# Output projection of differential attention issued tile by tile, on eight cores

## Chip, cores and metric

One Trainium2 chip, all eight cores. Every core runs the same program on its own sequence of the batch (8 sequences of 512 tokens, width 256). The metric is the device time in microseconds of the slowest core.

## What is computed

The reference is one layer. Cut to what matters here:

```python
Q, K, V = (proj(Wq), proj(Wk), proj(Wv))            # 16 heads, 2 x 16 wide; V 32 wide
A1 = where(causal, Q1 @ K1.T * scaling, -inf)       # two score matrices per head
A2 = where(causal, Q2 @ K2.T * scaling, -inf)
attn = softmax(A1) - lam * softmax(A2)
O = attn @ V
rms = sqrt(mean(O * O, axis=-1) + EPS)              # per head and query
O = O / rms * rms_scale * (1.0 - LAMBDA_INIT)
x = layernorm(X + Oc @ Wo.T)
# then a soft mixture of 8 experts:
logits = rmsnorm(x) @ rmsnorm(slot_embeds)          # dispatch and combine by softmax
out = layernorm(x + combine @ experts(dispatch.T @ rmsnorm(x)))
```

## The kernel before

**Tiling.** A core has N = 512 tokens in NT = 4 tiles of 128 and 16 heads in HG = 4 groups of GH = 4. Scores are computed per head in five units (L505 to L525), the exponential is taken by ScalarE (L759), the probabilities are transposed by TensorE in three units per head (`T`, L537) and copied out of PSUM by ScalarE or VectorE (`TE`, L767, L986). For one group of four heads the products with V add up in the one PSUM bank 7, `o_bank`, transposed: 128 rows are 4 heads of 32, columns are the 512 queries (`PW`, `PV`, L558).

**The order of the work** is one list, `ORDER`, written out by `attention_order` (L96): entries are (kind, a, b). Each engine walks the whole list and executes the entries that concern it, in that order; semaphores keep the engines together. The main part of the list comes from due times; the end, after the last scores, is written by hand and is what is changed. There `a` and `b` are heads 14 and 15, `p` and `q` are groups 2 and 3. In words:

- `CR`, `CW`, `CD` (L990, L995, L1001 on VectorE, L859 on GpSimd): reciprocal, weight, and scaling of the second softmax of a head. VectorE scales tiles 3 and 2 (512 and 384 wide), GpSimd tiles 0 and 1. GpSimd then forms `eps_sum` of the group.
- `OC` (L1005, VectorE): copies the group's O from bank 7 to `o_sb`. `OS` (L773, ScalarE): squares it from `o_sb` into `o_sq`; it waits for `OC`. `MS` (L570, TensorE): the mean of the squares of each head, per tile a product with the 128x4 `head_mean`.
- `MR` (L1010, VectorE): mean square plus eps terms; for groups 0 to 2 GpSimd then takes the power -1/2 (L889), for group 3 ScalarE takes the root (L780) and VectorE the reciprocal (L1019). `SQ` (L777) loads ScalarE's table for the root ahead of time.
- `RW` (L1024, VectorE): widens the factors to 32 columns per head, `inv_wide`. `RT` (L577, TensorE): transposes them, four 128x128. `RX` (L1029, VectorE): multiplies `o_sb` with them into `on`.
- `WR` (L585, TensorE): writes the residual x of a tile to PSUM bank 0, 1, 2 or 3. `WO` (L593, TensorE): adds the output projection to it. (`WO`, group, half) is two products in a row, tiles 0 and 1 or tiles 2 and 3; those of the last group set `wo_ready` per tile.

```python
for qt in range(2 * b, 2 * b + 2):
    last = mm(psum[:, qt, 0:D], on[:, a, P * qt:P * qt + P], w_o[:, a, :],
              start=False, stop=a == HG - 1)
```

**Banks.** `MISC_BANK` (L131) gives each of QK, V, SN, MS and RT a PSUM bank; after the first `PW` it is bank 6, and each of them waits until the previous user of its bank was read. `MS` and `RT` of the last group are put in bank 7 (L134).

**After the list** TensorE transposes the normalized x, tile by tile (L611). Ahead of the tile, and once behind all, it computes `FILLERS[qt]` products of the identity with itself that nobody reads (L605); they keep the engine going while it waits. VectorE takes the mean and variance of each tile of x1 from PSUM as it is ready (bn_stats L1046, bn_aggr L1055), bounds (L1049) and centres it (L1051), GpSimd takes a power per tile (L894), ScalarE scales tiles 0 and 1 (L785), VectorE tiles 2 and 3 (L1059). ScalarE splits the transposed x into a rounded part (`xn_t_hi`, L788), VectorE takes the rest (L1071), and the logits of the experts follow (L628).

Of the kernel before, what the change touches and what calls it, by code (L numbers as in the profile page):

```python
# [23 lines left out]
ACT = mybir.ActivationFunctionType  # L24
AX = mybir.AxisListType

NB, N, D = 8, 512, 256
# [3 lines left out]
P = 128  # L31
NT, DC, HG, HC = N // P, D // P, HD // P, HID // P
# [57 lines left out]

FILLERS = (5, 2, 3, 0, 5)


def attention_order():  # L96
    first, second = ([(kind, hg, b) for b in range(2) for kind in ("Q0", "Q1", "Q2", "QK", "QH", "QL")] for hg in range(2))
    order = first + [("SS", 0, 0)] + second + [(kind, j, 0) for j in range(NT) for kind in ("V", "VE")]
    order += [("NS", 0, 0)] + [(kind, n // 2, n % 2) for n in range(SN_PIECES) for kind in ("SN", "SE")]
    steps = [(at, (kind, a, b)) for kind, a, b, at in OTHER_STEPS]  # L100
    steps += [(NU * (H // 2 + 2 * n + k) + 3.4, (kind, n, 0)) for n in range(SN_PIECES) for k, kind in enumerate(("NH", "NL"))]
    steps += [(NU * h + at, (kind, h, b)) for h in range(H) for kind, b, at in HEAD_STEPS]
    steps += [(first + at, (kind, hg, b)) for (hg, b), first in QK_FROM.items() for kind, at in QK_STEPS]
    steps += [(NU * GH * hg + at, (kind, hg, b)) for hg in range(HG - 2) for kind, b, at in GROUP_STEPS]
    steps += [(at, (kind, HG - 2, b)) for kind, b, at in LATE_PV]
    steps.sort(key=lambda x: x[0])

    scores = [("S", h, u) for h in range(H) for u in range(NU)]
    order += scores[:S_AHEAD]
    for n, (_, h, u) in enumerate(scores):  # L110
        order += scores[n + S_AHEAD:n + S_AHEAD + 1] + [("E", h, u)] + [step for at, step in steps if n <= at < n + 1]

    a, b, p, q = H - 2, H - 1, HG - 2, HG - 1
    assert set(step for at, step in steps if at >= NU * H) == {
        (kind, h, u) for h in (a, b) for u in range(NTU) for kind in ("T", "TE")} | {
        (kind, b, 0) for kind in ("CR", "CW", "CD")}
    return order + [
        ("WR", 0, 0), ("WR", 1, 0), ("CR", b, 0), ("T", a, 0), ("CW", b, 0), ("T", a, 1), ("OC", p, 0), ("TE", a, 0),
        ("CD", b, 0), ("TE", a, 1), ("T", a, 2), ("TE", a, 2), ("OS", p, 0), ("WR", 2, 0), ("T", b, 0), ("MS", p, 0),
        ("MR", p, 0), ("T", b, 1), ("TE", b, 0), ("TE", b, 1), ("T", b, 2), ("PW", q, 0), ("PV", q, 0), ("TE", b, 2),  # L120
        ("SQ", 0, 0), ("PV", q, 1), ("PV", q, 3), ("PV", q, 2), ("WR", 3, 0), ("WO", 0, 0), ("OC", q, 0), ("OS", q, 0),
        ("RW", p, 0), ("MS", q, 0), ("RT", p, 0), ("MR", q, 0), ("WO", 0, 1), ("RX", p, 0), ("RW", q, 0), ("RT", q, 0),
        ("WO", 1, 0), ("WO", 1, 1), ("RX", q, 0), ("WO", p, 0), ("WO", p, 1), ("WO", q, 0), ("WO", q, 1)]


ORDER = attention_order()
MISC = [x for x in ORDER if x[0] in ("QK", "V", "SN", "MS", "RT")]
# [2 lines left out]
N_EARLY, N_BOTH = (sum(x in MISC for x in ORDER[:ORDER.index(x)]) for x in (("S", 0, 0), ("PW", 0, 0)))  # L130
MISC_BANK = [BANKS[n % (4 if n < N_EARLY else 2 if n < N_BOTH else 1)] for n in range(len(MISC))]  # L131

for step in ("MS", "RT"):
    MISC_BANK[MISC.index((step, HG - 1, 0))] = BANKS[1]  # L134


def t_reader(h, u):
# [6 lines left out]
def layer(nc, t, out):  # L144
    ctx = ExitStack()
    with ctx:
# [258 lines left out]
        with nc.Block() as block:  # L405
# [62 lines left out]
            def _(pe):  # L468
                mm = nc.tensor.matmul

                for kind, a, b in ORDER:
# [52 lines left out]
                    elif kind == "T":  # L524
                        n = t_seq(a, b)  # L525
                        if n >= 2:
                            pe.wait_ge(*trans_read(n - 2))
                        else:
                            pe.wait_ge(*misc_read_early(4 + n))
                        if b == 0:  # L530
                            pe.wait_ge(scaled, a + 1)
                            pe.wait_ge(scaled_p, a + 1)
                        blocks = [(j, col, qt) for j, col in T_UNITS[b] for qt in range(j, NT)]
                        for j, col, qt in blocks:
                            for branch in range(2):

                                last = mm(t_bank(n)[:, col + P * (qt - j):col + P * (qt - j) + P],  # L537
                                          prob[a % P_SLOTS][:, branch, P_COL[qt] + P * j:P_COL[qt] + P * j + P],
                                          ident[:], start=branch == 0 and (j, col, qt) == blocks[0], stop=branch == 1,
                                          is_transpose=True, skip_group_check=True)  # L540
                        last.then_inc(trans_ready, 1)
                    elif kind in ("PW", "PV"):

                        unit = next(u for u in range(NTU) if any(j == b for j, _ in T_UNITS[u]))
                        for k in range(2):
                            pe.wait_ge(*trans_read(t_seq(GH * a + GH - 1, unit) - k))
                        if kind == "PW":

                            if a:
                                pe.wait_ge(o_copied, a)  # L550
                            else:
                                pe.wait_ge(*misc_read_early(7))

                        cut = N // 2 if b == PV_ORDER[0] else P * b
                        begin, end = (0, cut) if kind == "PW" else (cut, N)
                        for k in range(GH):
                            h = GH * a + k
                            last = mm(o_bank[DV * k:DV * k + DV, begin:end], v_sb[:, b, DV * h:DV * h + DV],  # L558
                                      attn_t[h % AT_SLOTS][:, T_COL[b] + begin - P * b:T_COL[b] + end - P * b],
                                      start=kind == "PW", stop=b == PV_ORDER[-1],  # L560
                                      skip_group_check=True)
                        if b == PV_ORDER[-1]:
                            last.then_inc(o_ready, 1)
                    elif kind == "MS":

                        pe.wait_ge(o_squared, a + 1)
                        if a == 0:
                            pe.wait_ge(late_in, 16 * 5)
                        for qt in range(NT):
                            last = mm(misc_bank(n)[:, GH * qt:GH * qt + GH],  # L570
                                      o_sq[a % 2][:, P * qt:P * qt + P], head_mean[:], start=True, stop=True)
                        last.then_inc(misc_ready, 1)
                    elif kind == "RT":

                        pe.wait_ge(wide_ready, a + 1)
                        for qt in range(NT):
                            last = nc.tensor.transpose(  # L577
                                misc_bank(n)[:, P * qt:P * qt + P],
                                inv_wide[:, GH * qt:GH * qt + GH, :].rearrange("p h d -> p (h d)"), ident[:])
                        last.then_inc(misc_ready, 1)  # L580
                    elif kind == "WR":

                        pe.wait_ge(exp_done, NU * H - S_BANKS + a + 1)
                        pe.wait_ge(late_in, 16 * 5)
                        mm(psum[:, a, 0:D], ident[:], x_res[:, a, :], start=True, stop=False)  # L585
                    elif kind == "WO":

                        if (a, b) == (0, 0):
                            pe.wait_ge(wo_scaled, 1)

                        pe.wait_ge(*misc_read(misc("RT", a, 0)))
                        for qt in range(2 * b, 2 * b + 2):
                            last = mm(psum[:, qt, 0:D], on[:, a, P * qt:P * qt + P], w_o[:, a, :],  # L593
                                      start=False, stop=a == HG - 1)
                            if a == HG - 1:
                                last.then_inc(wo_ready, 1)


                for c in range(DC):
# [126 lines left out]
            def _(act):  # L726
# [4 lines left out]
                for kind, a, b in ORDER:  # L731
# [35 lines left out]
                        ac(attn_t[a % AT_SLOTS][:, T_AT[b]:T_AT[b] + T_SIZE[b]], t_bank(n)[:, 0:T_SIZE[b]],  # L767
                           ACT.Copy).then_inc(trans_free[n % 2], 1)
                    elif kind == "OS":
                        act.wait_ge(o_copied, a + 1)  # L770
                        if a >= 2:
                            act.wait_ge(misc_ready, misc("MS", a - 2, 0) + 1)
                        ac(o_sq[a % 2][:], o_sb[a % 2][:], ACT.Square).then_inc(o_squared, 1)  # L773
                    elif kind == "SQ":

                        act.wait_ge(consts_ready, 1)
# [143 lines left out]
            def _(dve):  # L920
# [9 lines left out]
                for kind, a, b in ORDER:  # L930
# [71 lines left out]
                        last.then_inc(scaled, 1)  # L1002
                    elif kind == "OC":
                        dve.wait_ge(o_ready, a + 1)
                        v.tensor_copy(o_sb[a % 2][:], o_bank).then_inc(o_copied, 1)  # L1005
                    elif kind == "MR":
                        m = misc("MS", a, b)
# [189 lines left out]
```

## Time and profile before

| | before |
|---|---|
| median of 3 runs | 259.85 us (259.51 to 260.2) |
| the profiled execution's own time | 259.53 us |
| its span, on its slowest core (6) | 257.6 us |
| spans of the eight cores | 254.8 to 257.6 us |
| busy share of TensorE (matmul), VectorE, ScalarE, GpSimd | 87%, 77%, 61%, 29% |
| mean granted TensorE clock, cores | 0.963 to 0.973 |

Times within a trace are microseconds from the start of the span of core 6. A row of the timeline reads: start, duration, engine, line, operation, output and inputs, shapes, how many instructions are merged in it, and in brackets how long the engine stood idle before it and what ended that. PE is TensorE's matmul, PEld its weight load, DVE VectorE, ACT ScalarE, POOL GpSimd. One product in full fp32 leaves two records, a transpose one. Matmuls are pipelined and their ends are modelled, so their starts are the firmer number.

### The profile page before, as it was taken

To read this page: it belongs to the slowest core of one execution; us is meant where nothing else is said; L and a number is where in the kernel's file an instruction comes from. 1 tells how busy PE (TensorE), PEld (TensorE's weight loads), DVE (VectorE), ACT (ScalarE), POOL (GpSimd) and SP (SyncE) were. 2 spreads that over 40 slices of the span, in tenths; PEclk is the share of its full clock that TensorE was granted. 3 is DMA by queue.
4 is the path that set the end of the run, shared out by engine and by line. 5 is a ranking of instruction groups with operands and counts; after the bars stand their busy time and mean duration, and the time that the engine had idled before them with its cause. 6 is when DMAs were issued, how large, how long until landed. Compare 5 with 4: busy or idle time off the path is not lost.

```text
span 257.6 us, 4450 instructions; the slowest of 8 cores (254.8 to 257.6 us)
## 1 busy us (share of the span) xinstructions
PE 224.1 (87%) x1590; PEld 185.3 (72%) x1590; DVE 197.8 (77%) x410; ACT 157.9 (61%) x446; POOL 74.6 (29%) x97
## 2 busy tenths in 40 slices
PE   0498494999879999899999999998997999999990
PEld 0383173777657777677797787777897999899990
DVE  2043637588889999999872379875899999999954
ACT  1010467687889998899784027866566498885100
POOL 5006300111211355741844054000000048193003
PEclk9999778699999999999999999999999999999997
DMA  6959859995781740000079940000089797000002
GB/s 104 371 147 220 179 197 178 269 391 193 183 180 66 166 82 4 0 4 0 4 234 299 291 156 1 0 3 0 3 247 296 215 305 245 0 0 3 0 1 81
DMA packets 10966, 34.27 MB, mean 133 GB/s; under 512 B 1600, under 2 KB 2624, under 8 KB 8640
## 3 DMA queue, kind: packets, MB, share of 16 engines
q1 hardware_dynamic: 10080, 31.17, 43.4%
q10 hardware_dynamic: 864, 2.82, 3.6%
q8 instruction: 12, 0.20, 0.3%
q14 instruction: 10, 0.08, 0.1%
HBM read 29.26 MB, written 4.72 MB: 132 GB/s over the span
## 4 chain that ended last, share of the span: by engine, by line
PE 39%; DVE 37%; DMA 12%; ACT 5%; issue 4%; POOL 2%; POOLq 0%; DVEq 0%; ACTq 0%
DMA qk_scr<-stage 8%; DVE neg_max L980 7%; PE psum L537 6%; DVE w_lo L1106 5%; PE psum L485 4%; DMA w_qk<-in_w_qk 4%; PE psum L512 3%; DVE h_hi L1098 3%; DVE max_run L1110 3%; DVE prob L1001 3%; PE psum L558 3%; DVE h_lo L1099 3%; PE psum L593 2%; DVE logits L1129 2%; DVE attn_t L986 1%
## 5 line engine op out<-in xcount | busy, mean ns | idle before, releaser
L759 ACT ACTIVATE prob<-psum,neg_max 128x512 f32<-128x512 f32 (+3 forms) x128 | 65.8, 536 | 8.8 <-DVE neg_max L980 8.4
L980 DVE TENSOR_REDUCE neg_max<-psum 128x1 f32<-128x384 f32 (+1 forms) x96 | 43.3, 498 | 6.4 <-PE psum L522 5.5
L512 PE MATMUL psum<-k_stack,q_stack 128*128 128x512 f32 (+3 forms) x128 | 41.1, 390 | 7.1 <-ACT prob L759 7.0
L537 PE MATMUL psum<-ident,prob 128*128 128x128 f32 x320 | 42.6, 273 | 0.8 <-POOL prob L859 0.8
L537 PEld LDWEIGHTS psum<-ident,prob 128*128 128x128 f32 x320 | 35.9, 142 | 1.8 <-issue 1.0
L512 PEld LDWEIGHTS psum<-k_stack,q_stack 128*128 128x128 f32 x128 | 22.1, 198 | 18.2 <-ACT prob L759 13.6
L859 POOL TENSOR_TENSOR prob<-prob,weight 128x128 f32<-128x128 f32 (+1 forms) x32 | 15.8, 514 | 66.3 <-DVE weight L995 66.0
L675 PE MATMUL psum<-slots_t,w 128*128 128x128 f32 x256 | 30.0, 275 | 0.9 <-ACT slots_t L803 0.9
L675 PEld LDWEIGHTS psum<-slots_t,w 128*128 128x128 f32 x256 | 29.3, 192 | 1.2 <-issue 1.1
L485 PE MATMUL psum<-x_t,w_qk 128*128 128x256 f32 x64 | 21.4, 465 | 9.8 <-DMA w_qk<-in_w_qk 9.8
L759 ACT ACTIVATION_READ_ACCUMULATOR prob<-psum,neg_max 128x1 f32 x128 | 27.4, 214 | 0.0
L485 PEld LDWEIGHTS psum<-x_t,w_qk 128*128 128x128 f32 x64 | 13.9, 242 | 11.4 <-DMA w_qk<-in_w_qk 9.8
L831 ACT ACTIVATE w_hi<-w 128x1024 fp32r<-128x1024 f32 x16 | 16.1, 1057 | 9.6 <-PE psum L688 7.4
L1106 DVE TENSOR_TENSOR w_lo<-w,w_hi 128x1024 fp32r<-128x1024 f32 x16 | 21.4, 1380 | 0.2 <-ACT w_hi L831 0.2
L522 PE MATMUL psum<-mask_b,ident_b 128*128 128x256 bf16 (+1 forms) x80 | 21.5, 269 | 0.0
L813 ACT ACTIVATE h_sb<-psum,b_sb 128x128 f32<-128x128 f32 x64 | 17.9, 373 | 5.6 <-PE psum L675 5.5
L767 ACT ACTIVATE attn_t<-psum 128x512 f32<-128x512 f32 (+1 forms) x33 | 16.6, 505 | 5.2 <-PE psum L537 5.2
L686 PE MATMUL psum<-w_hi,h_hi 128*128 128x256 f32 x64 | 18.7, 293 | 0.7 <-DVE h_lo L1099 0.5
L1001 DVE TENSOR_SCALAR prob<-prob,weight 128x512 f32<-128x512 f32 (+1 forms) x32 | 18.9, 629 | 0.0
L742 ACT ACTIVATE stage<-psum 128x512 fp32r<-128x512 f32 x8 | 4.8, 595 | 21.8 <-PE psum L485 12.3
L687 PE MATMUL psum<-w_lo,h_hi 128*128 128x256 f32 x64 | 18.1, 282 | 0.0
L688 PE MATMUL psum<-w_hi,h_lo 128*128 128x256 f32 x64 | 18.1, 282 | 0.0
(141 smaller groups left out, 461.1 us busy)
## 6 DMA issues: line engine op xcount, KB each, us to landing
w<-in_w SPq DMA_DIRECT2D x16, 1024.0 KB, 9.0
qk_scr<-stage SPq DMA_DIRECT2D x16, 256.0 KB
q_stack<-qk_scr SPq DMA_DIRECT2D x8, 256.0 KB, 4.5
k_stack<-qk_scr SPq DMA_DIRECT2D x8, 256.0 KB, 5.4
slot_raw<-in_slot ACTq DMA_DIRECT2D x1, 1024.0 KB, 12.2
q_stack<-qk_scr SPq DMA_DIRECT2D x8, 128.0 KB, 4.9
k_stack<-qk_scr SPq DMA_DIRECT2D x8, 128.0 KB, 6.2
b_sb<-in_b SPq DMA_DIRECT2D x1, 1024.0 KB, 11.5
```

The lines of the kernel that those rows point to most:

```text
L485: last = mm(misc_bank(n)[:, cols], w_qk[:, a, b, c, :], x_t[:, c, cols], start=c == 0, stop=c == DC - 1)
L512: mm(s_bank(n)[:, col:col + KEYS[qt]], q_stack[hg % 2][:, branch, a % GH, P * qt:P * qt + P], k_stack[hg % 2][:, a % GH, 0:KEYS[qt]], star ...
L522: mm(out, ident_b[:], mask_b[:, 0:blocks, :], start=False, stop=True, skip_group_check=True)\
L537: last = mm(t_bank(n)[:, col + P * (qt - j):col + P * (qt - j) + P], prob[a % P_SLOTS][:, branch, P_COL[qt] + P * j:P_COL[qt] + P * j + P] ...
L675: last = mm(h_bank(n)[:, S * q:S * q + S], w1_sb[k][:, c, P * hc:P * hc + P], slots_t[:, c, S * e:S * e + S], start=c == 0, stop=c == DC - 1)
L686: mm(eo_bank(e), hi, w2_hi[e % 2][:, hc, :], start=hc == 0, stop=False)
L687: mm(eo_bank(e), hi, w2_lo[k][:, hc, :], start=False, stop=False)
L688: last = mm(eo_bank(e), lo, w2_hi[e % 2][:, hc, :], start=False, stop=hc == HC - 1)
L759: last = ac(prob[a % P_SLOTS][:, branch, P_COL[qt]:P_COL[qt] + KEYS[qt]], s_bank(n)[:, col:col + KEYS[qt]], ACT.Exp, scale=-1.0, bias=neg_ ...
L980: last = v.tensor_reduce(neg_max[:, a, branch, qt:qt + 1], s_bank(n)[:, col:col + KEYS[qt]], AX.X, ALU.min)
L1001: last = v.tensor_scalar(p2, p2, weight2[:, a, qt:qt + 1], None, ALU.mult)
L1106: v.tensor_tensor(w2_lo[e % W_SLOTS][:, 4 * k:4 * k + 4, :], w2, w2_hi[e % 2][:, 4 * k:4 * k + 4, :].bitcast(F32), ALU.subtract).then_inc( ...
```

## The change

The hand-written end of the list is put in another order, and what goes with it. `WO` now is one product of one tile: (`WO`, group, tile). On TensorE, `MS` of group 2 goes behind the second transpose unit of head 15; after the last products with V comes `RT` of group 2, then all four tiles of group 0, `MS` of group 3, all four tiles of group 1, `RT` of group 3, and groups 2 and 3 by tiles: tiles 0 and 1 of group 2, tiles 0 and 1 of group 3, then tile 2 and tile 3 of both. On VectorE, `CD` of head 15 goes ahead of `OC` of group 2, and `OC` of group 3 behind `RW` and `RX` of group 2. `OS` of group 3 squares O straight from bank 7, and `OC` of group 3 waits for it. `MS` of group 3 is in bank 6 now, only its `RT` in bank 7, with a wait for the copy. Unread products: 10 instead of 15. ScalarE, GpSimd and SyncE keep their order.

```diff
-FILLERS = (5, 2, 3, 0, 5)
+FILLERS = (0, 2, 2, 1, 5)
...
-        ("WR", 0, 0), ("WR", 1, 0), ("CR", b, 0), ("T", a, 0), ("CW", b, 0), ("T", a, 1), ("OC", p, 0), ("TE", a, 0),
-        ("CD", b, 0), ("TE", a, 1), ("T", a, 2), ("TE", a, 2), ("OS", p, 0), ("WR", 2, 0), ("T", b, 0), ("MS", p, 0),
-        ("MR", p, 0), ("T", b, 1), ("TE", b, 0), ("TE", b, 1), ("T", b, 2), ("PW", q, 0), ("PV", q, 0), ("TE", b, 2),
-        ("SQ", 0, 0), ("PV", q, 1), ("PV", q, 3), ("PV", q, 2), ("WR", 3, 0), ("WO", 0, 0), ("OC", q, 0), ("OS", q, 0),
-        ("RW", p, 0), ("MS", q, 0), ("RT", p, 0), ("MR", q, 0), ("WO", 0, 1), ("RX", p, 0), ("RW", q, 0), ("RT", q, 0),
-        ("WO", 1, 0), ("WO", 1, 1), ("RX", q, 0), ("WO", p, 0), ("WO", p, 1), ("WO", q, 0), ("WO", q, 1)]
+        ("WR", 0, 0), ("WR", 1, 0), ("CR", b, 0), ("T", a, 0), ("CW", b, 0), ("T", a, 1), ("CD", b, 0), ("TE", a, 0),
+        ("TE", a, 1), ("T", a, 2), ("TE", a, 2), ("WR", 2, 0), ("OC", p, 0), ("T", b, 0), ("OS", p, 0), ("T", b, 1),
+        ("TE", b, 0), ("TE", b, 1), ("MS", p, 0), ("MR", p, 0), ("T", b, 2), ("PW", q, 0), ("PV", q, 0), ("TE", b, 2),
+        ("SQ", 0, 0), ("PV", q, 1), ("RW", p, 0), ("PV", q, 3), ("PV", q, 2), ("WR", 3, 0), ("RT", p, 0),
+        ("OS", q, 0), ("RX", p, 0), ("OC", q, 0)] + [("WO", 0, qt) for qt in range(NT)] + [
+        ("MS", q, 0), ("MR", q, 0), ("WO", 1, 0), ("WO", 1, 1), ("RW", q, 0), ("WO", 1, 2), ("WO", 1, 3), ("RT", q, 0),
+        ("WO", p, 0), ("WO", p, 1), ("RX", q, 0), ("WO", q, 0), ("WO", q, 1), ("WO", p, 2), ("WO", q, 2),
+        ("WO", p, 3), ("WO", q, 3)]
...
-for step in ("MS", "RT"):
-    MISC_BANK[MISC.index((step, HG - 1, 0))] = BANKS[1]
+MISC_BANK[MISC.index(("RT", HG - 1, 0))] = BANKS[1]
...
                     elif kind == "RT":
                         pe.wait_ge(wide_ready, a + 1)
+                        if a == HG - 1:
+                            pe.wait_ge(o_copied, HG)
...
-                        for qt in range(2 * b, 2 * b + 2):
-                            last = mm(psum[:, qt, 0:D], on[:, a, P * qt:P * qt + P], w_o[:, a, :],
-                                      start=False, stop=a == HG - 1)
-                            if a == HG - 1:
-                                last.then_inc(wo_ready, 1)
+                        last = mm(psum[:, b, 0:D], on[:, a, P * b:P * b + P], w_o[:, a, :],
+                                  start=False, stop=a == HG - 1)
+                        if a == HG - 1:
+                            last.then_inc(wo_ready, 1)
...
                     elif kind == "OS":
-                        act.wait_ge(o_copied, a + 1)
+                        if a == HG - 1:
+                            act.wait_ge(o_ready, a + 1)
+                        else:
+                            act.wait_ge(o_copied, a + 1)
...
-                        ac(o_sq[a % 2][:], o_sb[a % 2][:], ACT.Square).then_inc(o_squared, 1)
+                        ac(o_sq[a % 2][:], o_bank if a == HG - 1 else o_sb[a % 2][:], ACT.Square).then_inc(o_squared, 1)
...
                     elif kind == "OC":
                         dve.wait_ge(o_ready, a + 1)
+                        if a == HG - 1:
+                            dve.wait_ge(o_squared, a + 1)
                         v.tensor_copy(o_sb[a % 2][:], o_bank).then_inc(o_copied, 1)
```

## Rows read from the trace of the kernel before

**Rows 1.** The page: engines' busy time, and the costliest group of instructions.

```profile
PE 224.1 (87%) x1590; PEld 185.3 (72%) x1590; DVE 197.8 (77%) x410; ACT 157.9 (61%) x446; POOL 74.6 (29%) x97
...
L759 ACT ACTIVATE prob<-psum,neg_max 128x512 f32<-128x512 f32 (+3 forms) x128 | 65.8, 536 | 8.8 <-DVE neg_max L980 8.4
```

**Rows 2.** The chain that ended last, 125 to 190 us: start, duration.

```profile
136.12 1.36 PE psum L537 x12
...
144.99 5.18 PE psum L593 x24
```

**Rows 3.** The timeline of TensorE's matmuls, 139.5 to 146 us.

```profile
139.72 0.70 PE L585 MATMUL psum<-x_res,ident 128*128 128x256 f32 x2
140.25 1.03 PE L593 MATMUL psum<-w_o,on 128*128 128x256 f32 x4
141.35 1.03 PE L570 MATMUL psum<-head_mean,o_sq 128*128 128x4 f32 x8
142.24 0.63 PE L577 MATMUL psum<-ident,inv_wide 128*128 128x128 f32 x4
142.71 1.03 PE L593 MATMUL psum<-w_o,on 128*128 128x256 f32 x4
144.36 0.63 PE L577 MATMUL psum<-ident,inv_wide 128*128 128x128 f32 x4 [0.63 <-DVE inv_wide L1024]
...
144.83 5.34 PE L593 MATMUL psum<-w_o,on 128*128 128x256 f32 x24
```

**Rows 4.** GpSimd's powers (min/median/max ns, first and last start), then the timeline beside TensorE.

```profile
L889 POOL TENSOR_TENSOR inv_rms<-mean_sq,powers x3: 2929/2931/2938, 100.2 to 136.5; 128x16 f32<-128x16 f32 x3
...
139.85 0.69 DVE L1005 COPY o_sb<-psum 128x512 f32<-128x512 f32 x1 [2.07 <-PE psum L558]
...
140.58 0.63 ACT L773 ACTIVATE o_sq<-o_sb 128x512 f32<-128x512 f32 x1 [1.15 <-DVE o_sb L1005]
...
142.41 0.17 DVE L1010 TENSOR_TENSOR mean_sq<-psum,eps_sum 128x16 f32<-128x16 f32 x1 [1.54 <-PE psum L570]
...
142.68 0.21 ACT L780 ACTIVATE last_rms<-mean_sq 128x16 f32<-128x16 f32 x1 [1.47 <-DVEq L1014]
...
142.91 0.69 DVE L1029 TENSOR_TENSOR on<-o_sb,psum 128x512 f32<-128x512 f32 x1 [0.32 <-PE psum L577]
143.51 0.24 DVE L1019 RECIPROCAL inv_rms<-last_rms 128x16 f32<-128x16 f32 x1
143.79 0.43 DVE L1024 COPY inv_wide<-inv_rms 128x512 f32<-128x512 f32 x1
...
145.03 0.69 DVE L1029 TENSOR_TENSOR on<-o_sb,psum 128x512 f32<-128x512 f32 x1 [0.81 <-PE psum L577]
```

**Rows 5.** The timeline of VectorE: the first and the last of four bn_stats.

```profile
148.92 0.43 DVE L1046 BATCH_NORM_STATS2 stat<-psum 128x6 f32<-128x256 f32 x1 [3.20 <-PE psum L593]
...
151.18 0.40 DVE L1046 BATCH_NORM_STATS2 stat<-psum 128x6 f32<-128x256 f32 x1
```

**Rows 6.** The timeline, 151 to 155 us: weight loads of tiles 2 and 3 and fillers, xn_t.

```profile
153.00 0.20 PEld L611 LDWEIGHTS psum<-ident,xn 128*128 128x128 f32 x2
153.43 0.20 PEld L611 LDWEIGHTS psum<-ident,xn 128*128 128x128 f32 x2 [0.22 <-DVE xn L1059]
153.60 1.20 PEld L605 LDWEIGHTS psum<-ident 128*128 128x128 f32 x10
...
153.90 1.09 ACT L788 ACTIVATE xn_t_hi<-psum 128x512 fp32r<-128x512 f32 x2 [1.95 <-PE psum L611]
```

**Rows 7.** Tile prob, 132 to 135 us: the scalings of head 15 (min/median/max ns).

```profile
L859 POOL TENSOR_TENSOR prob<-prob,weight x2: 399/508/616, 132.6 to 132.9; 128x128 f32<-128x128 f32 x1, 128x256 f32<-128x256 f32 x1
L1001 DVE TENSOR_SCALAR prob<-prob,weight x2: 424/620/817, 133.0 to 133.7; 128x512 f32<-128x512 f32 x1, 128x384 f32<-128x384 f32 x1
```

**Rows 8.** Stretches: length, busy time of PE, PEld, DVE, ACT, POOL, granted clock, DMA share, GB/s.

```profile
40.00:44.00 4.00, 1.25 (x6) 0.79 (x6) 2.45 (x8) 2.77 (x12) 0.00 (x0) 0.86 1.09 177
...
196.00:200.00 4.00, 2.28 (x21) 2.09 (x20) 3.86 (x9) 1.88 (x7) 0.00 (x0) 1.00 1.00 299
```

## The prediction, written before the changed kernel was run

> **What bounds the kernel now.** I read the page first: TensorE is busy for 87% of the span [rows 1]. That says nothing about one stage, so the next view is the chain that ended last, cut to the end of attention. From 136.12 to 150.17 us nearly all of it is TensorE, from head 15's transposes through the last P·V products to 5.18 us of output projection without a break [rows 2]. Then I read TensorE's instructions in order of time [rows 3]. Counted from the first record of one group to the first of the next, this is what each step costs TensorE: the residual product WR of one tile 0.53 us (139.72 to 140.25), a projection product 5.18 / 12 = 0.432 us (it leaves two records), the last group's mean square 0.89 us (141.35 to 142.24), a transpose of the factors RT 0.47 us (142.24 to 142.71; 144.36 to 144.83). There are two idle stretches: 140.25 + 0.86 = 141.11 to 141.35, the wait for the square, and 142.71 + 0.86 = 143.57 to 144.36, the wait for the last factors. Together they are 1.03 us.
>
> The engines beside it [rows 4]: the last O is there at 139.85, VectorE copies it, ScalarE squares the copy from 140.58 to 141.21, VectorE adds the mean square at 142.41, ScalarE's root starts at 142.68, RX of the third group (0.69) stands on VectorE ahead of the reciprocal, which starts at 143.51, and the widening is at 143.79. The last RX starts at 145.03.
>
> What follows the projection matters more than its end. The normalization of x1 starts when the first tile is complete. In the old order all products but the last three are over by then: the first bn_stats starts at 148.92, and from there VectorE paces itself: the fourth starts at 151.18, 2.26 us later [rows 5]. All four tiles were complete by 150.2, so **the start of tile 0 counts, not the end of tile 3**. The chain ends in the scaling of tiles 2 and 3, the last transposes (weight load at 153.43) and the split of xn_t at 153.90 [rows 6]. From there the expert layer runs on its own waits. Its remaining loads of weights are issued behind TensorE's counters, and the list of waits of 150 to 258 us names no DMA, so what is won at 153.90 reaches the end one to one.
>
> **The change part by part.**
> *MS of the third group one step later.* It trades places with the 8 transposes of head 15's second unit. The same work fills TensorE without a gap in either order, so the last P·V starts when it did. 12 transposes take 1.36 us [rows 2], so the mean square starts 0.9 later. GpSimd's power, started at 136.5 and 2.93 us long [rows 4], becomes 137.4 to 140.3. VectorE widens it from 140.34. From widening to first transpose is 0.57 us, start to start (143.79 to 144.36), so RT of group 3 can start at 140.91.
>
> *OC of the third group behind CD on VectorE.* CD's two scalings take 0.82 and 0.42 [rows 7] and come ahead of the copy (0.69). Copy and scalings together are as long as before, so ScalarE's square, in the same place in its queue, starts within 0.1 of where it did, before 134.4, and is over by 135.0. Its reader on TensorE now starts at 136.1. Hidden, with 1.1 us of room. CD ends 0.6 earlier, which gives nothing, as TensorE is in earlier transposes and in WR until 134.2. CD now runs wholly beside GpSimd's half of the same scaling, which began at 132.6 and took until 133.5. The 0.82 is a 512-wide scaling half beside it, the 0.42 a 384-wide one that ran alone [rows 7]. If both stretch alike, CD ends at 133.8: still hidden. The Trainium skill (Perfetto Trace Analysis, Optimizing Scalar/DVE Operations) says that GpSimd and VectorE share an SBUF read port, which a two-port VectorE operation holds alone. By that rule the two would run one behind the other, CD would be over only at about 134.2, and the time would be at most 0.1 us worse.
>
> *Square from PSUM, copy behind it.* No row here squares from PSUM. From SBUF it takes 0.63 [rows 4], and ScalarE's 128x512 exponential from PSUM is 0.54 in the mean of its forms [rows 1]; I take 0.63, as the same operation. It starts at 139.85 and is over by 140.5. TensorE asks for it only at 143.1, so the 0.24 us wait is gone and 2.6 us of room are there. The copy OC of the last group now waits for the square, but it also stands behind RX of group 3 on VectorE: 142.27 to 142.96. Queued behind it are the mean-square sum (144.2) and, on TensorE, RT into bank 7 (145.7). Both are later. Cost nothing; were the square twice as long, still nothing.
>
> *Order on TensorE after P·V.* WR to 140.25. **New wait**: RT of group 3 stands first in line and cannot start before 140.91: 0.66 us of idle, with everything else on TensorE behind it. RT to 141.38. Group 0, four products, 1.73, to 143.11. RX of group 3 starts 0.67 behind its transposes (144.36 to 145.03 in the rows), 141.58, and frees bank 6 at 142.27, in time for MS. MS to 144.00. Group 1, 1.73, to 145.73. The factors meanwhile, at the distances of [rows 4]: sum 0.17 behind the next start, 144.17, root 0.27 later at 144.44, reciprocal 0.26 later at 144.70 as no RX is in its way, widening 0.28 later at 144.98, RT possible at 145.55. It is hidden by 0.18, so the second idle stretch is gone. RT 145.73 to 146.20. Group 2 for tiles 0 and 1 to 147.06. The last RX runs 146.40 to 147.09 and TensorE sees it some 0.12 later: 147.21. Tile 0 is complete after 0.43, at 147.64, and bn_stats starts 0.20 later, as 144.83 + 9 x 0.432 = 148.72 stands to 148.92. So **first bn_stats at 147.84, before 148.92**. The rest at VectorE's distance is 2.26 later: 150.10. TensorE completes the fourth tile for 150.00; it keeps ahead by 0.1. The fourth bn_stats is at 150.10 against 151.18: **1.08 us earlier**, though TensorE's last product ends only 150.01 - 149.80 = 0.21 earlier.
>
> *Unread products 5, 2, 3, 0, 5 to 0, 2, 2, 1, 5.* The last 5 are 10 weight loads in 1.20 us [rows 6], 0.23 for one product. The 5 ahead of the first transpose lay in the wait for tile 0, and the fewer ones later lie in the waits for tiles 1 and 2. The new 1 ahead of the last transposes: two weight loads of tile 2 and two of the filler at 0.11 each from 153.00 end at 153.44, and tile 3 was ready at 153.43 [rows 6]; all of it moves by the same 1.08. Costs 0.01. If that cover is gone, 0.23 each.
>
> **Sum.** 259.53 (the profiled execution, of which 257.6 is span and 1.93 lies around it) - 1.08 + 0.01 = 258.46. The median of the runs is 0.32 above that execution, so I forecast 259.85 - 1.07 = **258.8 us**. Bounds: with TensorE's steps as long as the pieces of the chain and the modelled durations say (WR and RT 0.63 in place of 0.53 and 0.47, MS 1.03 in place of 0.89 [rows 3]) it is 0.10 + 0.32 + 0.14 = 0.56 later: 0.5 us of gain. With no wait ahead of the first RT it would be 0.66 more: 1.7 us of gain, though nothing in the rows takes that wait away.
>
> **Rivals.**
> *TensorE paces to the end (17%).* Its steps come out at the long end, or tile 3 and not tile 0 sets the time. For it: in the chain view the time is TensorE's, my slack is 0.1 us, and only 0.21 us of idle is won there. Against: the 12 products show 0.432 each with no gap, and four tiles' statistics follow VectorE's own distance. It gives 0.2 to 0.5 us: 259.5.
> *RT held by the power (3%), slower.* The place is the new wait at 140.25. Each us by which GpSimd's power ends later than 140.3 is a us on TensorE, 1:1. From 1.1 us (RT at 142.0) the gain is gone; from 1.9 us it is slower by over 0.3%. It takes the power being late by a step more than it was moved: 260.7 then. Against: the three powers of the trace lie between 2929 and 2938 ns [rows 4].
> *The clock (4%), slower.* With 5 fewer unread products, and waits of 0.66, 0.15 and some 0.3 between the transposes, TensorE's clock could fall to half rate ahead of the logits. The trace shows such a fall: in 40 to 44 us TensorE was busy 1.25 of 4 us and the granted clock was 0.86. It also shows 196 to 200 us with 2.28 of 4 busy and the clock at 1.00 [rows 8], and after the change 152 to 156 holds more than that, some 3 us. If it fell, 4 us of matmuls at 1.2 GHz would cost 2 us: 259.85 - 1.1 + 2 = 260.8. The Trainium skill (TensorE: Matmul & The Clock Gate, What's actually happening) says that the gate's rest state is half rate and activity releases it; by that rule fewer products can only lower the clock. The 196 us row weighs more here.
> *The list changes nothing*: excluded, as every engine walks the same list and three of them get another sequence.
>
> **Numbers.** Forecast case 76%, of which 3 lie under 0.3%; TensorE pace 17%, all within 0.3%; slower cases 7%. About 0.3%, 0.78 us, is what a measurement of this kernel can tell from no change. Faster 0.73, same 0.20, slower 0.07. Range: gains of 1.4 to 0.5 us, and some 0.3 us by which medians of few runs wander (259.51 to 260.2): 258.1 to 259.6. The slower cases are left out.
>
> **What would show it.** Steps right: TensorE idle for 0.6 to 0.7 us, for VectorE's widening, before the first RT; no wait for the square; none ahead of the last RT; the first bn_stats 8.1 us behind the first record of WR 3 (before: 148.92 - 139.72 = 9.2); four bn_stats over 2.26 us; ScalarE's xn_t_hi 13.1 us behind WR 3 (before 14.2); the granted clock 1.00 from 140 to 160 us. Wrong: bn_stats waiting for TensorE between tiles; a power that ends over 0.5 us behind WR 3; a first logit at under 1.00 of the clock.

## The result, and the profile after

| | before | changed |
|---|---|---|
| median of 10 runs each | 260.2 us | 258.98 us |
| ratio, 95% interval | | 0.9957, 0.9941 to 0.9973 |
| the profiled execution's own time, span of its slowest core | 259.53, 257.6 us | 258.83, 256.9 us |

The change makes the kernel 0.43% faster, 0.27% to 0.59% by the interval; that is 1.1 us, with 1.07 forecast. Measured a second time (experiment 9) the ratio was 0.9977 (0.9959 to 0.9994), so 0.2 to 1.1 us. Totals carry more than the stage does: the cores reach the end of the scores between 125.9 and 130.1 us in one execution, and the slowest counts. So I measure the stage itself, on every core, by three marks: w0, the issue of the first weights that wait for the last scores; WR3, the first record of the residual product of tile 3; and the start of xn_t_hi on ScalarE.

| us, eight cores each | before | changed | forecast |
|---|---|---|---|
| w0 to WR3 | 10.67 to 10.68 | 10.55 to 10.57 | no change |
| WR3 to first bn_stats | 9.20 to 9.21 | 8.09 to 8.10 | 8.1 |
| first to fourth bn_stats | 2.26 to 2.27 | 2.26 to 2.27 | 2.26 |
| fourth bn_stats to xn_t_hi | 2.71 to 2.73 | 2.73 to 2.75 | +0.01 |
| w0 to xn_t_hi | 24.86 to 24.87 | 23.65 to 23.67 | |
| xn_t_hi to the end | 103.15 to 103.79 | 103.10 to 103.74 | no change |

The stage is 1.20 us shorter on every core, and nothing is given back behind it. Some executions are slow, with a lower clock granted to the cores of one die; the medians above include them, the ratios leave them out, and of the traces of experiments 1 to 4, in which cores 4 to 7 were granted 0.81 of TensorE's clock from 194 to 198 us, only the stage is compared, where every core had 1.00. Below, TensorE in the changed kernel, on its slowest core, core 1, a timeline (all times 0.94 later than in the rows of before, where WR3 is at 139.72):

```profile
140.66 0.70 PE L588 MATMUL psum<-x_res,ident 128*128 128x256 f32 x2
141.83 0.63 PE L580 MATMUL psum<-ident,inv_wide 128*128 128x128 f32 x4 [0.47 <-DVE inv_wide L1031]
142.29 1.89 PE L595 MATMUL psum<-w_o,on 128*128 128x256 f32 x8
144.02 0.95 PE L571 MATMUL psum<-head_mean,o_sq 128*128 128x4 f32 x8
144.83 1.97 PE L595 MATMUL psum<-w_o,on 128*128 128x256 f32 x8
146.64 0.60 PE L580 MATMUL psum<-ident,inv_wide 128*128 128x128 f32 x4
147.08 3.80 PE L595 MATMUL psum<-w_o,on 128*128 128x256 f32 x16
```

Against [rows 3]: the new wait stands in the second row, RT of group 2 starts 1.17 behind WR3, where the next instruction started 0.53 behind it before; that is a wait of 0.64. The transposes of the last factors have no bracket any more. The mean square took 0.81 from start to start, and one wait is left inside the last row: 16 records take 3.80, where 0.216 each and the end of the last, as in [rows 3], make 3.62. That is the wait for the last RX, 0.15 in the forecast. VectorE, ScalarE and GpSimd beside it, same core:

```profile
138.29 2.93 POOL L894 TENSOR_TENSOR inv_rms<-mean_sq,powers 128x16 f32<-128x16 f32 x1 [2.85 <-DVEq L1021]
...
140.80 0.60 ACT L778 ACTIVATE o_sq<-psum 128x512 f32<-128x512 f32 x1 [0.43 <-PE psum L559]
141.25 0.43 DVE L1031 COPY inv_wide<-inv_rms 128x512 f32<-128x512 f32 x1 [3.10 <-POOL inv_rms L894]
...
142.49 0.69 DVE L1036 TENSOR_TENSOR on<-o_sb,psum 128x512 f32<-128x512 f32 x1 [0.81 <-PE psum L580]
143.10 0.69 DVE L1012 COPY o_sb<-psum 128x512 f32<-128x512 f32 x1
...
147.28 0.69 DVE L1036 TENSOR_TENSOR on<-o_sb,psum 128x512 f32<-128x512 f32 x1 [1.04 <-PE psum L580]
...
148.76 0.43 DVE L1053 BATCH_NORM_STATS2 stat<-psum 128x6 f32<-128x256 f32 x1 [0.79 <-PE psum L595]
...
151.02 0.40 DVE L1053 BATCH_NORM_STATS2 stat<-psum 128x6 f32<-128x256 f32 x1
```

The square from PSUM took 0.60 and was over 2.6 us before TensorE wanted it. The power now ends at 141.22, behind WR3, and VectorE stood idle 3.10 us for it; the widening and TensorE follow. The fourth bn_stats has no bracket: VectorE still paces the four tiles, as in [rows 5].

### The profile page after: what moved, and what is told of

The parts are those of the page before. It is cut to its first block, busy times and chain, and to the rows that moved or that the text cites. A ratio compares the mean times of both kernels' runs of the same rounds, so it can differ in the third digit from the quotient of the medians.

```text
span 256.9 us, 4431 instructions; the slowest of 8 cores (252.7 to 256.9 us)
## 1 busy us (share of the span) xinstructions
PE 224.5 (87%) x1580; PEld 184.4 (72%) x1580; DVE 199.0 (77%) x410; ACT 158.1 (62%) x446; POOL 74.8 (29%) x97
## 4 chain that ended last, share of the span: by engine, by line
PE 36%; DVE 36%; DMA 16%; ACT 5%; issue 3%; POOL 3%; SPq 0%; POOLq 0%; DVEq 0%; ACTq 0%
DMA qk_scr<-stage 9%; DVE neg_max L985 7%; PE psum L538 6%; DVE w_lo L1113 5%; PE psum L513 4%; PE psum L486 4%; DMA k_stack<-qk_scr 3%; DMA w_qk<-in_w_qk 3%; DVE h_hi L1105 3%; DVE max_run L1117 3%; DVE h_lo L1106 3%; DVE prob L1006 2%; PE psum L595 2%; DVE logits L1136 2%; PE psum L559 2%
## 5 line engine op out<-in xcount | busy, mean ns | idle before, releaser
L513 PE MATMUL psum<-k_stack,q_stack 128*128 128x512 f32 (+3 forms) x128 | 42.8, 405 | 8.6 <-ACT prob L761 6.6
L538 PE MATMUL psum<-ident,prob 128*128 128x128 f32 x320 | 43.5, 277 | 0.8 <-POOL prob L864 0.8
L538 PEld LDWEIGHTS psum<-ident,prob 128*128 128x128 f32 x320 | 36.8, 145 | 1.7 <-issue 1.0
L513 PEld LDWEIGHTS psum<-k_stack,q_stack 128*128 128x128 f32 x128 | 23.1, 206 | 20.1 <-ACT prob L761 13.3
L486 PE MATMUL psum<-x_t,w_qk 128*128 128x256 f32 x64 | 20.8, 453 | 8.5 <-DMA w_qk<-in_w_qk 8.5
L523 PE MATMUL psum<-mask_b,ident_b 128*128 128x256 bf16 (+1 forms) x80 | 22.3, 279 | 0.0
L486 PEld LDWEIGHTS psum<-x_t,w_qk 128*128 128x128 f32 x64 | 13.3, 232 | 9.7 <-DMA w_qk<-in_w_qk 8.5
```

Of the source, the lines that this page charges most:

```text
L486: last = mm(misc_bank(n)[:, cols], w_qk[:, a, b, c, :], x_t[:, c, cols], start=c == 0, stop=c == DC - 1)
L513: mm(s_bank(n)[:, col:col + KEYS[qt]], q_stack[hg % 2][:, branch, a % GH, P * qt:P * qt + P], k_stack[hg % 2][:, a % GH, 0:KEYS[qt]], star ...
L523: mm(out, ident_b[:], mask_b[:, 0:blocks, :], start=False, stop=True, skip_group_check=True)\
```

## Experiments

The marks are those of the table, in us over all eight cores unless a core is named. The eight cores of a trace agree within 0.03 us in the stage.

**1. Only the scalings of head 15 ahead of the copy of O** (in the kernel before).

```diff
-... ("T", a, 1), ("OC", p, 0), ("TE", a, 0), ("CD", b, 0), ("TE", a, 1) ...
+... ("T", a, 1), ("CD", b, 0), ("TE", a, 0), ("OC", p, 0), ("TE", a, 1) ...
```

> The kernel before, with CD of head 15 ahead of OC of group 2 on VectorE and nothing else changed. Yardsticks: from the issue of the first weights behind the scores to WR of tile 3, 10.68 us before and 10.56 after; to xn_t_hi, 24.87 before and 23.66 after. Theory: head 15's first transposes waited for CD by a hair, so this alone gives 0.11 us: 10.57 and 24.76. Rival, the 0.11 comes from the two transpose units now running without the mean square between them: 10.68 and 24.87.

Measured: w0 to WR3 10.91 to 10.94, w0 to xn_t_hi 25.10 to 25.13: 0.24 slower, where 0.11 faster was expected. TensorE's weight loads and ScalarE's square on core 7 (w0 at 129.20):

```profile
133.76 0.30 PEld L585 LDWEIGHTS psum<-x_res,ident 128*128 128x128 f32 x2
...
134.28 0.86 PEld L537 LDWEIGHTS psum<-ident,prob 128*128 128x128 f32 x8 [0.22 <-ACT attn_t L767]
...
134.73 0.63 ACT L773 ACTIVATE o_sq<-o_sb 128x512 f32<-128x512 f32 x1 [0.22 <-DVE o_sb L1005]
...
135.47 0.97 PEld L570 LDWEIGHTS psum<-head_mean,o_sq 128*128 128x128 f32 x8 [0.33 <-issue]
...
136.28 1.38 PEld L537 LDWEIGHTS psum<-ident,prob 128*128 128x128 f32 x12
```

Both halves are there. The transposes of head 15 do start earlier, 5.08 behind w0 against 5.20 before. But the copy of O now stands behind the scalings, so the square ends only at 135.36, and the weights of the mean square, still between the transposes, are loaded only at 135.47, after a pause of 0.33. (The bracket names no engine; the square is the one input that came late.) The expectation named the gain and forgot the reader of the square. It takes the second edit, the mean square behind one more transpose unit, to keep the 0.12: experiment 8 shows that edit undone.

**2 and 3. Only the order by tiles** (in the kernel before, the groups elsewhere on TensorE as they were), with the old and with the new unread products.

```diff
-("WO", p, 0), ("WO", p, 1), ("WO", q, 0), ("WO", q, 1)
+("WO", p, 0), ("WO", p, 1), ("RX", q, 0), ("WO", q, 0), ("WO", q, 1), ("WO", p, 2), ("WO", q, 2), ("WO", p, 3), ("WO", q, 3)
-FILLERS = (5, 2, 3, 0, 5)
+FILLERS = (0, 2, 2, 1, 5)      # in 3 alone
```

(entries of group 0 and 1 are split into tiles in their places, `WO` is one product as in the change)

> The kernel before, with only the order of the last groups of the projection by tiles, unread products as before (5, 2, 3, 0, 5). Theory, the start of tile 0 sets the time: bn_stats starts after 7 products behind the last RT and not after 9, so 0.87 us earlier: 8.33 us behind WR of tile 3 (9.20 before). The unread products then hold back the transposes: 5 from 150.01 end at 151.12, with 2 and 3 more the last tile's transposes come 0.50 earlier and not 0.87: 24.37 to xn_t_hi. Rival, TensorE's last product sets the time: 24.7 to 24.87.

> The same with the unread products 0, 2, 2, 1, 5. Theory: all of the 0.87 arrives, 24.00 us to xn_t_hi, 8.33 from WR of tile 3 to bn_stats. Rival, TensorE's last product sets the time: 24.7 to 24.87; or the unread products never held anything: the same as with 5, 2, 3, 0, 5.

Measured: WR3 to the first bn_stats 8.33 to 8.35 in both (8.33 expected), w0 to xn_t_hi 24.27 to 24.29 with the old unread products and 24.01 to 24.04 with the new. TensorE's work is the same and ends at the same time as before; 0.85 us came from the order of the last eight products alone. That refutes the rival by which TensorE's last product sets the time. With the old unread products TensorE was held by them, in experiment 2 on core 7:

```profile
144.76 5.34 PE L593 MATMUL psum<-w_o,on 128*128 128x256 f32 x24
149.95 1.28 PE L605 MATMUL psum<-ident 128*128 128x128 f32 x10
151.06 0.38 PE L611 MATMUL psum<-ident,xn 128*128 128x128 f32 x2
151.28 0.61 PE L605 MATMUL psum<-ident 128*128 128x128 f32 x4
151.72 0.38 PE L611 MATMUL psum<-ident,xn 128*128 128x128 f32 x2
151.94 0.83 PE L605 MATMUL psum<-ident 128*128 128x128 f32 x6
152.61 0.60 PE L611 MATMUL psum<-ident,xn 128*128 128x128 f32 x4
```

There is not one bracket in it: TensorE waits for nobody from the last product to the last transpose. Work that nobody reads had become the bound, and gave 0.26 of the 0.85 back.

**4. The order by groups in the changed kernel.**

```diff
-("WO", q, 0), ("WO", q, 1), ("WO", p, 2), ("WO", q, 2), ("WO", p, 3), ("WO", q, 3)
+("WO", p, 2), ("WO", p, 3), ("WO", q, 0), ("WO", q, 1), ("WO", q, 2), ("WO", q, 3)
```

> The changed kernel with the last two groups of the projection by groups (all tiles of group 2, then all tiles of group 3), nothing else. TensorE does the same work and ends at the same time. Theory, the start of tile 0 sets the time: bn_stats 0.68 later, 8.78 us behind WR of tile 3, and 24.34 to xn_t_hi (23.66 in the changed kernel). Rival, TensorE's last product sets the time: 23.66.

Measured: WR3 to bn_stats 8.78 to 8.79, w0 to xn_t_hi 24.34 to 24.37. So the order by tiles is worth 0.68 here. It moves tile 0 ahead by two products, 0.86, in either kernel; here tile 0 is then the third product behind the last RT and waits some 0.18 for the last RX, which in the old kernel the four products of group 1, behind RT there, cover.

**5. The square from the copy again.**

```diff
-("OS", q, 0), ("RX", p, 0), ("OC", q, 0)
+("RX", p, 0), ("OC", q, 0), ("OS", q, 0)
...
-ac(o_sq[a % 2][:], o_bank if a == HG - 1 else o_sb[a % 2][:], ACT.Square)
+ac(o_sq[a % 2][:], o_sb[a % 2][:], ACT.Square)
```

(and the waits with it: the square for the copy, no longer the copy for the square)

> The changed kernel with the last group's square taken from the copy again, so behind OC, which stands behind RX of group 2 on VectorE. Theory: the copy ends 3.13 us behind WR of tile 3, the square 0.66 later, and the mean square on TensorE starts 0.55 later than in the changed kernel; all behind it moves: 24.2 us from the first weights behind the scores to xn_t_hi (23.66 changed). Rival, it hides in the wait of TensorE for the last RX or in VectorE's pace: 23.66 to 23.8.

Measured: WR3 to bn_stats 8.74 to 8.75, w0 to xn_t_hi 24.30 to 24.31, so 0.65 later. On its page's core:

```profile
143.35 0.63 ACT L775 ACTIVATE o_sq<-o_sb 128x512 f32<-128x512 f32 x1 [3.44 <-DVE o_sb L1007]
144.12 1.02 PE L571 MATMUL psum<-head_mean,o_sq 128*128 128x4 f32 x8 [0.41 <-ACT o_sq L775]
```

With WR3 at 140.19 the mean square starts 3.93 behind it, against 144.02 - 140.66 = 3.36. The mean square comes 0.57 later, with 0.55 expected; the pause also makes the group itself 0.07 longer (0.88 from start to start, against 0.81). The square from PSUM pays not by its own 0.03 but because the copy sits behind RX in VectorE's queue.

**6, 7 and 12. Unread products** in the changed kernel: as before the change, none, and the last five alone.

```diff
-FILLERS = (0, 2, 2, 1, 5)
+FILLERS = (5, 2, 3, 0, 5)      # 6
+FILLERS = (0, 0, 0, 0, 0)      # 7
+FILLERS = (0, 0, 0, 0, 5)      # 12
```

> The changed kernel with the unread products 5, 2, 3, 0, 5 of before. Theory: 5 of them behind the last product, then 2 and 3 more, hold the last tile's transposes until 0.30 us later than now: 23.96 to xn_t_hi. Rival, they lie in waits: 23.66.

> The changed kernel with no unread product at all (0, 0, 0, 0, 0). Theory: the clock needs none of them here; the granted clock is 1.00 from 140 to 170 us, 23.66 to xn_t_hi, and the rest as long as before (103.1 to 103.8). Rival, they hold up the clock: a stretch under 1.00 behind xn_t, logits at half rate, 1 to 2 us longer from xn_t_hi to the end.

> The changed kernel with unread products 0, 0, 0, 0, 5: none between the transposes, five behind them. With none at all, four of eight cores fell to half clock around the first logits. Theory, the stretch of 1.6 us behind the last transpose is what lets it fall: with the five back the granted clock is 1.00 on all cores from 150 to 160 us, 23.65 to xn_t_hi and 103.1 to 103.8 from there to the end, on all. Rival, the waits between the transposes count as well: some cores still fall, with 104.6 or more to the end.

Measured for 6: w0 to xn_t_hi 23.91 to 23.92, 0.25 later than with the change's own. For 7: 23.64 to 23.65, so leaving out all the unread products gained 0.02 at most up to xn_t_hi. But from there to the end cores 1, 2, 3 and 6 took 104.59 to 105.20, the other four 103.16 to 103.80. The expectation that the clock needs none of them was wrong. Stretches of core 6 of this run, columns as in [rows 8]:

```profile
150.00:152.00 2.00, 1.21 (x6) 0.51 (x6) 1.16 (x5) 0.20 (x1) 1.79 (x4) 1.00 0.00 0
152.00:154.00 2.00, 1.02 (x4) 0.91 (x5) 1.80 (x4) 1.98 (x3) 1.92 (x3) 0.96 0.00 0
154.00:156.00 2.00, 2.00 (x6) 1.52 (x6) 1.89 (x4) 0.26 (x2) 1.61 (x1) 0.50 0.01 4
156.00:158.00 2.00, 2.00 (x8) 1.58 (x7) 0.39 (x1) 1.19 (x3) 0.00 (x0) 0.69 0.00 0
```

The granted clock is at the lower level, 1.2 GHz, during the first logits. On core 1 of the same run the matmuls show it, and what stood before them:

```profile
150.49 0.87 PE L613 MATMUL psum<-ident,xn 128*128 128x128 f32 x4 [0.56 <-DVE xn L1066]
152.58 0.47 PE L630 MATMUL psum<-xn_t_hi,sn_hi 128*128 128x512 f32 x1 [1.22 <-ACT xn_t_hi L793]
...
153.21 0.63 PE L630 MATMUL psum<-xn_t_hi,sn_hi 128*128 128x512 f32 x1
153.64 0.63 PE L631 MATMUL psum<-xn_t_hi,sn_lo 128*128 128x512 f32 x1
```

From start to start a 512-wide product takes 0.43 (153.21 to 153.64), where it takes 0.24 at full clock (154.60 to 154.84 on the same core in run 12). For 12: w0 to xn_t_hi 23.64 to 23.65 and 103.19 to 103.87 to the end, the clock 1.00 in every 2 us stretch from 150 to 160 us on all eight cores. So the five products in the 1.2 us wait behind the last transpose were enough to keep the clock, and the five between the transposes were not needed. This rests on one execution of eight cores each, and without any of them four cores kept the clock too. The change has both fives. The Trainium skill (TensorE: Matmul & The Clock Gate, What's actually happening) says that TensorE rests at half rate and that activity releases it; run 7 agrees, with 0.50 on four cores; in the changed kernel and in run 12, with the last five, it stayed 1.00 there.

**8. The mean square of group 2 back in its old place**, the rest as changed.

```diff
-("OS", p, 0), ("T", b, 1), ("TE", b, 0), ("TE", b, 1), ("MS", p, 0), ("MR", p, 0), ("T", b, 2)
+("OS", p, 0), ("MS", p, 0), ("MR", p, 0), ("T", b, 1), ("TE", b, 0), ("TE", b, 1), ("T", b, 2)
```

> The changed kernel with the mean square of group 2 back between the two transpose units of head 15, CD still ahead of OC. Theory, the 0.64 us wait of TensorE ahead of the first RT is the price of moving the mean square back: the power is done 0.7 earlier and the wait is gone, but the mean square now waits some 0.25 for the square, so 0.4 earlier in all, 23.25 us to xn_t_hi. Rival, the wait comes from something else: it stays, and 23.66 to 23.9.

Measured: w0 to WR3 10.91 to 10.94, so 0.36 later; WR3 to bn_stats 7.43 to 7.44, so 0.66 earlier; in all 23.36 to 23.38, 0.29 less than changed. The 0.66 is the whole of the new wait (0.64): it was the price of moving the mean square. The 0.36 is what the move bought: the 0.12 by which the changed kernel is ahead of the old one here, and the 0.24 by which experiment 1 was behind it. The move cost more than it bought, and in the changed kernel the order by tiles and the square pay for it.

**9 to 11. The changed kernel again, and two versions that fill the wait.** All timed on one chip, beside the kernel before.

```diff
# 10, two products of group 0 ahead of RT
-("WR", 3, 0), ("RT", p, 0), ("OS", q, 0), ("RX", p, 0), ("OC", q, 0)] + [("WO", 0, qt) for qt in range(NT)] + [
+("WR", 3, 0), ("WO", 0, 0), ("WO", 0, 1), ("RT", p, 0), ("OS", q, 0), ("RX", p, 0), ("OC", q, 0), ("WO", 0, 2), ("WO", 0, 3),
# 11, from WR of tile 3 on
+("WR", 3, 0), ("OS", q, 0), ("OC", q, 0), ("WO", 0, 0), ("MS", q, 0), ("MR", q, 0), ("WO", 0, 1), ("RT", p, 0), ("RW", q, 0),
+("RX", p, 0), ("WO", 0, 2), ("WO", 0, 3), ("RT", q, 0), ("WO", 1, 0), ("WO", p, 0), ("RX", q, 0), ("WO", q, 0)] + [
+("WO", hg, qt) for qt in range(1, NT) for hg in range(1, HG)]
```

> The changed kernel itself, on the same chip as the next two. 0.4% faster than before (1.1 us), 23.66 us from the first weights behind the scores to xn_t_hi.

> The changed kernel with two products of group 0 ahead of the first RT, in TensorE's new wait. Theory: the wait of 0.64 is filled, of which 0.14 comes back as a wait of the mean square for bank 6: 0.50 us less, 23.16 to xn_t_hi and 0.6% faster than before. Rival, the wait is hidden by VectorE's pace: 23.66, as the changed kernel.

> The changed kernel with the last group's mean square right behind the first product of group 0 and ahead of RT of group 2, OC of the last group ahead of RX, and both RT early; the rest of the projection by tiles. Theory: TensorE has no wait left from the last product with V to the last of the projection (0.64 and 0.15 now), and the tiles come at its own pace with VectorE waiting for the last: the fourth bn_stats 0.9 us earlier, 22.8 to xn_t_hi, 0.8% faster than before. Rival, VectorE's own chain of four tiles sets the time whatever TensorE does: 23.2 to 23.66.

| | w0 to xn_t_hi | ratio to before, 95% interval |
|---|---|---|
| 9, the changed kernel | 23.65 to 23.67 | 0.9977, 0.9959 to 0.9994 |
| 10, two products first | 23.18 to 23.19 | 0.9954, 0.9936 to 0.9971 |
| 11, mean square first | 22.93 to 22.94 | 0.9947, 0.9917 to 0.9976 |

Filling the wait gives 0.47 of the 0.50 expected. The mean square first gives 0.72 (22.93, with 22.8 expected), and refutes the rival by which VectorE's own chain sets the time (23.2 at best): now the tiles come at TensorE's pace, and VectorE waits for each. On its page's core:

```profile
143.78 0.60 PE L579 MATMUL psum<-ident,inv_wide 128*128 128x128 f32 x4
144.21 5.53 PE L594 MATMUL psum<-w_o,on 128*128 128x256 f32 x24
144.41 0.69 DVE L1035 TENSOR_TENSOR on<-o_sb,psum 128x512 f32<-128x512 f32 x1 [0.21 <-PE psum L579]
145.89 0.43 DVE L1052 BATCH_NORM_STATS2 stat<-psum 128x6 f32<-128x256 f32 x1 [0.79 <-PE psum L594]
...
149.78 0.43 DVE L1052 BATCH_NORM_STATS2 stat<-psum 128x6 f32<-128x256 f32 x1 [0.33 <-PE psum L594]
```

The last 12 products show 5.53 where [rows 3] have 5.34: tile 0 asks at 145.07 for an RX that ends at 145.10, and if TensorE sees it some 0.12 later, that accounts for 0.15 of the 0.19 between them. So one wait is left, against the expectation of none. In the stage both beat the changed kernel on every core; in the totals the intervals overlap, and 10 and 11 cannot be told apart. All three ratios came out nearer to 1 than expected (0.4%, 0.6%, 0.8% faster). The stage's gain does arrive: the mean span of the eight cores, over the same executions as the ratios, is 1.10, 1.81 and 1.86 us shorter than before (give or take 0.3), against 1.21, 1.68 and 1.93 in the stage. It is the slowest core that shows less of it.

## Why the prediction was right, and where it missed

*The start of tile 0 counts.* Shown twice: 0.85 us by the order alone in the old kernel, 0.68 in the changed one, with VectorE's 2.26 us for four tiles in all of these. The rival in which TensorE's last product sets the time would have given nothing in either.

*The new wait for the power.* Forecast RT 1.19 behind WR3, measured 1.17. That it comes from the moved mean square is shown by experiment 8. The rival of a late power did not come: it took 2.93 again.

*Square and copy.* 0.63 forecast, 0.60 measured. That the copy behind the square costs nothing fits; that the square from PSUM is worth about 0.6 here was not priced in the prediction, which counted only the 0.24 us wait of the old order. The sum was worked out for the whole list, with the copy in its new place, so it holds all the same.

*Steps on TensorE.* The mean square was taken at 0.89 and took 0.81, but the four products of group 1 behind it took 1.81 (144.83 to 146.64) and not 1.73, so the two together came out as forecast. RT of the last group started 5.98 behind WR3 for 6.01, and the first bn_stats came at 8.10 for 8.12. That these two sizes cancel was not foreseen.

*The step that failed: "CD ends 0.6 earlier, which gives nothing".* It gave 0.12, nearly all of the difference between the 1.07 forecast and the 1.20 measured (w0 to WR3: 10.68 to 10.56). I had TensorE in earlier transposes and in WR until 134.2. In the kernel before, its weight loads pause there for 0.33 us:

```profile
133.00 1.16 DVE L1001 TENSOR_SCALAR prob<-prob,weight 128x512 f32<-128x512 f32 x2
...
133.60 0.30 PEld L585 LDWEIGHTS psum<-x_res,ident 128*128 128x128 f32 x2
...
134.24 0.86 PEld L537 LDWEIGHTS psum<-ident,prob 128*128 128x128 f32 x8 [0.33 <-ACT attn_t L767]
```

The profile puts that wait down to ScalarE's copy out of PSUM. Experiment 1, in which CD and the copy of O changed places and nothing else did, shows that CD, over at 134.16, ended it: with CD over 0.22 earlier, counted from w0, the transposes started 0.12 earlier, and the pause was 0.22. CD beside GpSimd was forecast to end at 133.8. The Trainium skill's rule (Perfetto Trace Analysis, Optimizing Scalar/DVE Operations) is that the two engines share a port which a two-port operation of VectorE holds alone; by it the prediction had CD end at 134.2. Measured in the changed kernel:

```profile
133.58 1.41 DVE L1006 TENSOR_SCALAR prob<-prob,weight 128x512 f32<-128x512 f32 x2
```

It ends at 134.99, which is 133.93 by the clock of [rows 7] (w0 is 1.06 later here): between the two. Both engines took longer side by side, 1.41 for 1.16 and 1.15 for 0.97, and their records overlap almost wholly. Whether the port passed between them from one instruction to the next, no record shows. This stretch also made the square late: forecast within 0.1 of its old start, it started 0.34 later (135.63, against 134.23 + 1.06). With the mean square moved, nobody waited for it; in experiments 1 and 8, with the mean square in its old place, it cost 0.36 (w0 to WR3 10.92 in place of 10.56).

*Unread products.* The forecast priced their new set at 0.01; the stage from the fourth bn_stats to xn_t_hi is 0.02 longer. The prediction did not see that the old set would have cost 0.25 here. The clock did not fall after the change, in any core of two traces, from 140 to 162 us, so that rival is out for this change; but experiment 7 shows that it was a real one, and experiment 12 what was enough to keep it away.

*The sum.* 1.07 forecast, 1.20 in the stage, 1.1 in the total with an interval of 0.7 to 1.5. The stage goes from 24.87 to 24.28 by the order by tiles, to 24.02 by the unread products with it, and to 23.66 by the rest, of which 0.12 lies ahead of WR3. The prices of experiments 4 to 8 do not add up to 1.20, as each part that is undone changes which wait ends last.

## What to carry to other kernels

Where a chain of another engine begins with the first finished tile, order the products by when the first tile is complete and leave the total alone: it was worth 0.7 to 0.9 us with no work saved. Look at what stands first in the queue behind a moved step: the change moved a mean square back, made TensorE wait 0.64 us in front of work that was ready, and two products put ahead won 0.47 back. Unread products want to be revised with every move of what surrounds them: too many had become the bound, and with none at all the clock fell on four of eight cores.

## What the hardware showed beyond that

Without any unread product, TensorE's granted clock fell to half during the first logits on four of eight cores, though the longest single wait ahead of it was 1.22 us; the four others kept it in the same execution with the same waits. From xn_t_hi to the end the four took 104.59 to 105.20 us where cores at full clock take 103.1 to 103.8, so the fall cost 0.8 to 2.1 us. And a stage of 24 us repeated within 0.03 us over eight cores and several chips, where the whole kernel's times differ by 1 us: for an edit of this size the stage's own marks decide, not the total.
